# Writing the blank rows of the dispatch regions partly during attention, in twelve pieces of 1.6 MB

### What does this kernel compute?

```python
x = x + _L0_attn_ref(_layernorm(x), ...)   # 16 batches of 256 tokens, D = 128, 16 heads, softmax attention
x = x + _L0_ffn_ref(_layernorm(x), ...)    # gated recurrence over the 16 batches
x = x + _L1_attn_ref(_layernorm(x), ...)   # linear attention, elu features, rotary embedding
x = x + _L1_ffn_ref(_layernorm(x), ...)    # mixture of experts

def _L1_ffn_ref(x, Wr, br, W1, b1, W2, b2):   # 4096 tokens, E = 16 experts, hidden 256
    probs = jax.nn.softmax((xt @ Wr + br), axis=-1)
    w, idx = jax.lax.top_k(probs, 2)           # two experts for each token
    w = w / jnp.clip(jnp.sum(w, axis=-1, keepdims=True), 1e-09)
    comb = comb.at[jnp.arange(T)[:, None], idx].add(w)
    h = gelu(einsum('td,edh->teh', xt, W1) + b1)
    o = einsum('teh,eho->teo', h, W2) + b2
    y = xt + einsum('teo,te->to', o, comb)
```

### Which lines change?

The tile of blank rows is allocated and set earlier. In twelve iterations of the attention pipeline (n = 3 to 14) SyncE's queue writes 192 rows of each of the 16 regions, behind the loads of the stacks. Routing writes the other 1920 rows of each region in four transfers (before: 4224 rows in nine), and its scatters wait for the twelve early ones once, ahead of batch 0, and for the four late ones from batch 9 on.

```diff
+SOON = (3, 15)
+SOON_ROWS = 3
+SOON_OVER = 64
+BLANK_SOON = (SOON[1] - SOON[0]) * SOON_ROWS * SOON_OVER
...
+                if not isinstance(n, int) or SOON[0] <= n < SOON[1]:
+                    if at(n, SOON[0]):
+                        sp.wait_ge(t["fill_set"].sem, t["fill_set"].at(0))
+                    rows = t["disp"][0:E * REGION, :].rearrange("(e r) d -> e r d", e=E)[:, bass.ds((n - SOON[0]) * SOON_ROWS * SOON_OVER, SOON_ROWS * SOON_OVER), :]
+                    sp.dma_start(rows.rearrange("e (p n) d -> p e (n d)", n=SOON_ROWS),
+                                 t["fill"][0:SOON_OVER, 0:SOON_ROWS, :].rearrange("p (o n) d -> p o (n d)", o=1).broadcast_to([SOON_OVER, E, SOON_ROWS * ROW]))\
+                        .then_inc(t["blank_soon"].sem, 16)
...
+                pool.memset(t["fill"][:, :, 0:D + 1], 0.0).then_inc(t["fill_set"].sem, 1)
+                pool.memset(t["fill"][:, :, D + 1:ROW].bitcast(I32), NOWHERE).then_inc(t["fill_set"].sem, 1)
...
-N_BLANK = TOKENS // (BLANK * P) + 1
+N_BLANK = (REGION - BLANK_SOON) // (BLANK * P) + 1
...
-                n = BLANK if c + 1 < N_BLANK else 1
+                n = BLANK if c + 1 < N_BLANK else BLANK - 1
+                first = BLANK_SOON + c * BLANK * P
...
-                    if b * S % (BLANK * P) == 0:
-                        c = b * S // (BLANK * P)
+                    if b == 0:
+                        pool.wait_ge(t["blank_soon"].sem, t["blank_soon"].at(0))
+                    if b * S >= BLANK_SOON and (b * S - BLANK_SOON) % (BLANK * P) == 0:
+                        c = (b * S - BLANK_SOON) // (BLANK * P)
                         pool.wait_ge(blank[c % BLANKS].sem, blank[c % BLANKS].at(c // BLANKS))
```

More of the change, by code:

```diff
@@ L40 @@
 TWO_ONES = 1.0 + 0x3F80 / 2 ** 23
+E = 16
+TOKENS = B * S
+REGION = TOKENS + P
+ROW = D + 2
+NOWHERE = 4 * TOKENS
+BLANK = 4
+SOON = (3, 15)
+SOON_ROWS = 3
+SOON_OVER = 64
+BLANK_SOON = (SOON[1] - SOON[0]) * SOON_ROWS * SOON_OVER
 class Signal:
@@ L928, in _ @@
             pipeline(pe, iteration)
-E = 16
 HID = 256
 TOP = 2
-TOKENS = B * S
-REGION = TOKENS + P
 TILES = 80
 MOST_TILES = (TOP * TOKENS + E * (P - 1)) // P
-ROW = D + 2
-NOWHERE = 4 * TOKENS
 PAIR = 2
@@ L946 @@
 PLACE_BITS = 10
-BLANK = 4
 BLANKS = 3
-N_BLANK = TOKENS // (BLANK * P) + 1
+N_BLANK = (REGION - BLANK_SOON) // (BLANK * P) + 1
+assert BLANK_SOON % S == 0 and (REGION - BLANK_SOON) % (BLANK * P) == (BLANK - 1) * P
 IDLE_AT_PLAN = 10
@@ L1030, in linear_attention_and_routing @@
         t["blank"] = blank
-        fill_set, bsplit = sig("fill_set", 2), sig("bsplit", 6)
+        fill_set, bsplit = t["fill_set"], sig("bsplit", 6)
         bparts, brest = tmp("bparts", [E, PARTS, D], BF16), tmp("brest", [E, D])
@@ L1125, in _ @@
             for c in range(N_BLANK):
-                n = BLANK if c + 1 < N_BLANK else 1
+                n = BLANK if c + 1 < N_BLANK else BLANK - 1
+                first = BLANK_SOON + c * BLANK * P
                 if c >= BLANKS:
                     sp.wait_ge(blank[c % BLANKS].sem, blank[c % BLANKS].at(c // BLANKS - 1))
-                sp.dma_start(blanks[:, c * BLANK * P:(c * BLANK + n) * P, :].rearrange("e (p n) d -> p e (n d)", n=n),
+                sp.dma_start(blanks[:, first:first + n * P, :].rearrange("e (p n) d -> p e (n d)", n=n),
                              w["fill"][:, 0:n, :].rearrange("p (o n) d -> p o (n d)", o=1).broadcast_to([P, E, n * ROW]))\
@@ L1143, in _ @@
                 pool.memset(tiles[i][:, 0:E // 2], 0.0).then_inc(zeros_set.sem, 1)
-            pool.memset(w["fill"][:, :, 0:D + 1], 0.0).then_inc(fill_set.sem, 1)
-            pool.memset(w["fill"][:, :, D + 1:ROW].bitcast(I32), NOWHERE).then_inc(fill_set.sem, 1)
             pool.memset(w["bp"][:, :, :], 0.0).then_inc(bsplit.sem, 1)
@@ L1936, in program @@
         t["tablei"], t["table"] = sb("tablei", [1, 2, TILES], I32), Signal(nc, ctx, "table")
+        t["fill"] = w["fill"] = sb("fill", [P, BLANK, ROW])
+        t["fill_set"], t["blank_soon"] = Signal(nc, ctx, "fill_set", 2), Signal(nc, ctx, "blank_soon", 16 * (SOON[1] - SOON[0]))
         attention_and_recurrence(nc, ctx, t)
-        w.update(expert=sb("expert", [P, E, EXPERT_ROW]), b_all=sb("b_all", [E, D]),
-                 fill=sb("fill", [P, BLANK, ROW]))
+        w.update(expert=sb("expert", [P, E, EXPERT_ROW]), b_all=sb("b_all", [E, D]))
         w["bp"] = w["expert"][:, :, EXPERT:EXPERT_ROW]
```

### What did one profiled run look like?

One profiled execution on the slowest core, in us unless ns is written; L12 is line 12 of the kernel. 1 busy time (PEld: TensorE's weight loads), 2 busy tenths in 40 slices (PEclk: granted clock), 3 DMA queues, 4 the chain that ended last, 5 costly groups with the idle time before them and its releaser, 6 DMA issues. The chain is left out here.

```text
span 581.6 us, 13789 instructions
## 1 busy us (share of the span) xinstructions
PE 483.1 (83%) x4164; PEld 335.3 (58%) x4164; DVE 398.4 (69%) x932; ACT 344.6 (59%) x765; POOL 335.1 (58%) x483
## 2 busy tenths in 40 slices
PE   5767899999999999988887899998667999888700
PEld 4533455555555555544564566665556998787700
DVE  5767777887887888772235899999655785555206
ACT  2027677787777777767524787787541666555400
POOL 3544675566566666422231188888862677777740
PEclk9759999999999999999999999999758999999955
DMA  3665645343343444400019999999922323333229
GB/s 113 139 174 146 176 116 125 101 108 104 102 98 106 113 114 113 113 5 6 2 43 364 380 372 366 366 367 366 311 60 57 102 80 104 86 95 91 64 89 352
DMA packets 78748, 89.92 MB, mean 155 GB/s; under 512 B 8523, under 2 KB 56032, under 8 KB 78688
## 3 DMA queue, kind: packets, MB, share of 16 engines
q1 hardware_dynamic: 72424, 78.82, 45.4%
q0 software_dynamic: 4576, 8.47, 4.4%
q10 hardware_dynamic: 1688, 1.90, 1.4%
HBM read 30.40 MB, written 59.72 MB: 155 GB/s over the span
## 5 line engine op out<-in xcount | busy, mean ns | idle before, releaser
L576 ACT ACTIVATE probs<-p_exp 128x1024 f32<-128x1024 f32 x128 | 131.4, 1027 | 56.0 <-PE p_exp L680 55.4
L450 DVE TENSOR_REDUCE negmax<-p_max 128x4 f32<-128x1024 f32 x103 | 126.1, 1224 | 44.0 <-PE p_max L708 43.2
L1640 POOL DMA_INDIRECT back<-XN2T,rows x79 | 83.8, 1061 | 36.0 <-issue 20.8
L1160 POOL DMA_INDIRECT disp<-pay,pos x64 | 65.6, 1024 | 18.1 <-issue 17.8
L699 PE MATMUL p_out<-probs,V 128*32 128x256 f32 x1024 | 68.3, 385 | 0.0
L680 PE MATMUL p_exp<-QS,KS 64*128 64x256 bf16 x512 | 50.6, 276 | 8.1 <-ACT probs L576 5.3
L1765 ACT ACTIVATE hid<-p_qkv,own 128x128 f32<-128x128 f32 x150 | 42.8, 368 | 15.6 <-PE p_qkv L1803 15.6
L708 PE MATMUL p_max<-KS,QS 61*128 61x256 bf16 x412 | 41.2, 278 | 5.7 <-DVE negmax L450 2.7
L1695 DVE TENSOR_SCALAR own<-expert,every_bit 128x578 int32 x79 | 39.9, 545 | 8.5 <-issue 8.5
L680 PEld LDWEIGHTS p_exp<-QS,KS 64*128 64x128 bf16 x512 | 14.9, 94 | 51.7 <-ACT probs L576 30.7
L1803 PE MATMUL p_qkv<-XN2T,own 128*128 128x128 f32 x316 | 43.5, 281 | 0.8 <-ACT XN2T L1739 0.8
(11 more groups left out here) (272 smaller groups left out, 1174.0 us busy)
## 6 DMA issues: line engine op xcount, KB each, us to landing
disp<-fill SPq DMA_DIRECT2D x8, 4160.0 KB, 38.7
scratch<-part SPq DMA_DIRECT2D x32, 192.0 KB, 2.1
KS<-scratch SPq DMA_DIRECT2D x32, 192.0 KB, 3.5
QS<-scratch SPq DMA_DIRECT2D x28, 192.0 KB, 4.3
rows<-disp SPq DMA_DIRECT2D x79, 65.0 KB, 1.9
scratch<-part SPq DMA_DIRECT2D x32, 128.0 KB, 1.9
own<-back SPq DMA_DIRECT2D x8, 512.0 KB, 8.3
expert<-in_W_dram SPq DMA_DIRECT2D x1, 2064.0 KB, 8.9
```

The costliest lines, as they stand in the source:

```text
L450: dve.tensor_reduce(negmax[q][:, i, :, 2 * hp:2 * hp + 2], bank[:, :].rearrange("p (v w k) -> p v w k", v=HALF, k=S), AX.X, ALU.max, negat ...
L576: act.activation(probs[s % 4][:, :, :, :].rearrange("p v w q -> p (v w q)"), p_exp[:, :], ACT.Exp).then_inc(prob_s.sem, 1)
L1160: pool.indirect_dma_start(out=disp, out_offset=bass.IndirectOffsetOnAxis(ap=pos[q][:, i, k:k + 1], axis=0), in_=pay[q][:, k, i, :], in_off ...
L1640: pool.indirect_dma_start(out=back, out_offset=bass.IndirectOffsetOnAxis(ap=rows[r][:, h, D + 1:ROW].bitcast(U32), axis=0), in_=y[r][:, h, :],
```

### How long did it take before?

| what | value |
|---|---|
| time, median of 3 runs | 587.82 us (579.61 to 589.4) |
| the profiled execution's own time | 583.39 us |
| its span | 581.6 us |
| busy share: PE, DVE, ACT, POOL | 83%, 69%, 59%, 58% |
| HBM written | 59.72 MB |
| KS<-scratch and QS<-scratch, issue to landing, median | 3.5 and 4.3 us |
| disp<-fill (blank rows), issue to landing, median | 38.7 us |
| disp<-pay,pos (scatter) from 310 to 445 us, issue to landing, median | 6.2 us |
| piece of the chain that ended last: DMA disp<-pay,pos | starts at 415.20 us, 7.82 us long |

### Did it help?

The edit cost 3.1% of the run time.

| | kernel before | changed kernel |
|---|---|---|
| time, median (10 runs each) | 584.28 us (579.61 to 589.4) | 602.11 us (598.44 to 606.74) |
| ratio | | 1.0314, 95% interval 1.0266 to 1.0361 |
| profiled execution, its span | 583.39 us, 581.6 us | 604.85 us, 603.3 us |
| routing starts (first GpSimd instruction of the stage) | 301.10 us | 321.58 us |
| routing start to the end of the span | 280.5 us | 281.7 us |

The loss lies ahead of routing: in the profiled executions attention and recurrence end 20.5 us later (the medians of all runs lie 17.8 us apart). Of what the change was to take off routing nothing comes back (281.7 against 280.5 us).

What follows compares the result with a forecast made beforehand. DMA was not taken to set routing's pace, where VectorE and GpSimd stay busy; TensorE is busy 59.38 of 60 us in attention. Routing -2.5 us and attention +1 us gave -1.5 us from 587.8, taken as 586 us, range 577 to 594 us.

Steps and rivals of the forecast that it cites:

- A blank of 1.6 MB takes 4.4 us at 366 GB/s: In attention, each early blank transfer was taken to run at 366 GB/s, the full DMA rate seen from 350 to 380 us.
- a gap of 3.4 us: In attention, from the stack loads' landing at about 200.8 to the next writes at 204.16; the blank overruns it by 1.0 us.
- +1 us in all: In attention, the summed cost of blanks overrunning the gap, about 0.1 us reaching TensorE for each of the twelve.
- The strongest way to the other side: In attention, half rate from 64 partitions: 8.8 us per blank, 5.4 us overrun, 22 us, 609 us; slower by over 2%: 0.08.
- GpSimd's idle 2.53 us: In routing before 425.13, after a scatter landing in 7.82 us delays ScalarE's payload buffer; its removal was to give -2.5 us.
- Most of the 19 MB that leave routing: In routing, blank traffic taken off DMA engines that do not set the pace; no more than 2.5 us gained there.

### Why was the prediction wrong: the blank transfer runs at half the assumed rate?

The prediction was 586 us, within 2% of before; measured were 602.11 us, a ratio of 1.0314. The main cause: each early blank of 1.6 MB, one of the twelve transfers of blank rows moved into attention, reads its source from partitions 0 to 63. Its rate falls to about 200 GB/s within about 3 us alone on the DMA engines, it lands 10.7 us after its issue, and so it holds up the next batch's writes and stack loads, for which TensorE then stops. With the same transfer read from partitions 32 to 95, and nothing else changed, it ran at 352 to 356 GB/s and the kernel took 583.19 us, a ratio of 1.0059.

- **"A blank of 1.6 MB takes 4.4 us at 366 GB/s."** This step failed. The rate was taken from the blanks written during routing, which read 128 partitions, and laid on a transfer that reads 64. In the batch looked at it ran alone for 1.5 us at 332 GB/s and fell, within 1.5 us more, to 187 to 197 GB/s. The smaller packets (1560 bytes against 2080) were not the reason, since the same packets ran at 352 to 356 GB/s from partitions 32 to 95. Which partitions are read could be seen in the diff.
- **"Between the landing of the stacks and the next batch's writes is a gap of 3.4 us; the blank overruns it by 1.0 us, of which 0.1 us reaches TensorE, +1 us in all."** This held for the rate that it assumed: read from partitions 32 to 95, one blank landed 1.1 us past the next write, and the attention stage was no longer than before (237.5 against 237.7 us). With half the bytes, 0.8 MB landing in 6.0 us, the kernel took 581.61 us, as before. The overrun was mis-sized because of the rate. In one batch of the changed kernel the blank lasted about 4.4 us beyond the next write (202.01 to 206.5 us), and each batch grew by 1.66 us, 19.9 us over twelve.
- **"The strongest way to the other side: half the rate from 64 partitions, 609 us."** This is what happened. The mechanism was right, and its price was near, 22 us forecast against 19.9; a time slower by over 2% had been given a chance of 0.08. Its reason was incomplete: 64 partitions are not slow as such, 0 to 63 and 64 to 127 are, 32 to 95 are not.
- **"In routing GpSimd's idle 2.53 us, put down to a scatter that lands late behind the blanks, goes, -2.5 us."** This failed as well, though the transfers it blamed did get faster: the scatters of routing land in 2.4 us (median) after the change, against 6.2. GpSimd idles 2.33 us all the same, as its timeline in the changed kernel shows:

```profile
439.32 1.36 POOL L1181 TENSOR_TENSOR roots<-roots,power 128x4 f32<-128x4 f32 x1
...
448.04 1.04 POOL L1181 TENSOR_TENSOR roots<-roots,power 128x4 f32<-128x4 f32 x1 [2.33 <-DVE roots L1367]
```

  The chain that ended last (the work followed back from the last instruction) has no scatter's landing there any more. It runs through matmuls of TensorE and the payload copies of ScalarE, and TensorE's granted clock falls to half (1.2 GHz) at this place in the changed kernel, as it does in the kernel before (0.50 from 416 to 422 us). Pieces of that chain, one batch apart (start us, length us):

```profile
433.37 0.53 PE p_kvo L1507 x4
...
439.92 1.24 PE p_kvo L1507 x4
```

  The same four matmuls go from 0.53 to 1.24 us. Stretches of the changed kernel give the clock (the column before the DMA share) as 1.00 and then 0.57:

```profile
433.00:439.00 6.00, 3.44 (x25) 2.77 (x25) 5.09 (x27) 3.82 (x11) 4.89 (x5) 1.00 0.15 46
439.00:445.00 6.00, 4.54 (x18) 3.70 (x18) 3.00 (x18) 1.68 (x5) 4.83 (x6) 0.57 0.11 34
```

  In the first of them TensorE was busy 3.44 of 6 us, less than in the stretches ahead of it (4.43 to 5.57). The reading is that two waits lay side by side, of which the profile names only the one that ends last, and that taking it away uncovered the other. No run held the clock up there, so that the slow clock makes up the second wait is argued, not shown.
- **"Most of the 19 MB that leave routing leave it from beside the critical path."** Right: from the start of routing to the end it is 280.5 us before and 281.7 us after, and between two powers of GpSimd with four scatters it is 6.69 us before (409.53 to 416.22) and 6.69 us after (432.63 to 439.32).

### What carries over to other kernels?

Before a transfer is moved into a gap, take its rate from a transfer with the same source or target partitions and the same shape, not from the busiest one on the page, and compare its landing with the start of the next transfer that the critical path needs. When a DMA needs fewer than 128 partitions, which ones it takes may matter as much as its bytes: here 32 to 95 in place of 0 to 63 took the ratio to the kernel before from 1.0314 to 1.0059, about 15 us. A gap bears a small overrun and not a large one: half the size cost nothing, the full size at full rate landed 1.1 us past the next write and cost attention nothing, and the full size at about half the rate cost 1.66 us each time. A stop of TensorE may cost more than its length: with the blanks on ScalarE's queue it was busy only 1.91 of 8 us once, and its granted clock was 0.59 in the next 8 us.

### What did the runs show of the hardware that was not expected?

- A blank from a slow set of partitions does not run slowly from its start: 332 GB/s in its first 1.5 us alone on the engines, 197 and 187 GB/s from 3 us on. A transfer of half the bytes, from partitions 0 to 31, was mostly over by then: near its end it ran at 349 GB/s in one batch and at 211 GB/s in another. What sets the length of the fast phase stays open.
- The DMA share reads 1.00 to 1.06 in either case, at 197 and at 356 GB/s. A full share does not tell that the bytes flow at the full rate; the GB/s beside it do.
- A slow transfer reaches the queue that issues behind it: the issue of two small writes went from 0.82 to 2.66 us while the blank was in flight, and with the blank on ScalarE's queue SyncE's stack loads took up to 5.09 us to issue.
